# Column sums ahead of the values, token copies ahead of both, and a rearranged handover to the last stage

**Profile.** One profiled execution on the slowest core, in us unless ns is written; L12 is line 12 of the kernel. 1 busy time (PEld: TensorE's weight loads), 2 busy tenths in 40 slices (PEclk: granted clock), 3 DMA queues, 4 the chain that ended last, 5 costly groups with the idle time before them and its releaser, 6 DMA issues.

```text
span 5073.1 us, 39588 instructions
## 1 busy us (share of the span) xinstructions
PE 2972.2 (59%) x10488; PEld 808.5 (16%) x10622; DVE 4132.7 (81%) x4298; ACT 4710.3 (93%) x1261; POOL 3291.8 (65%) x1980
## 2 busy tenths in 40 slices
PE   5555545555555455565555656565655566466799
PEld 3001111111111000000011111111111111121344
DVE  5778898898889778777788787878888797878577
ACT  4999999999999999999999999999999999999521
POOL 3467777877787767666776677666766676667000
PEclk8667887887788766756678778697968778786899
DMA  2000000000000000000010001010100101010200
GB/s 94 5 7 22 23 26 27 23 29 18 29 23 25 30 11 11 11 7 6 13 30 31 32 27 38 10 46 10 48 17 26 37 27 37 7 49 2 85 33 13
DMA packets 98905, 132.71 MB, mean 26 GB/s; under 512 B 37095, under 2 KB 74614, under 8 KB 98743
## 3 DMA queue, kind: packets, MB, share of 16 engines
q1 hardware_dynamic: 97167, 127.55, 8.0%
q0 software_dynamic: 576, 2.10, 0.1%
q10 hardware_dynamic: 1000, 1.31, 0.1%
HBM read 98.82 MB, written 31.98 MB: 26 GB/s over the span
## 4 chain that ended last, share of the span: by engine, by line
ACT 56%; issue 17%; DVE 16%; PE 7%; DVEq 0%; DMA 0%; ACTq 0%; SPq 0%
ACT X L1631 15%; ACT X L1623 11%; ACT X L1615 9%; ACT X L1604 8%; ACT X L1651 8%; DVE ncol L1259 6%; DVE X L1247 4%; PE psum L1871 3%; ACT X L1647 2%; DVE X L1233 1%; ACT L1615 1%; PE psum L1079 1%; PE psum L1053 1%; PE psum L1094 1%; ACT L1628 1%
## 5 line engine op out<-in xcount | busy, mean ns | idle before, releaser
L1053 PE MATMUL psum<-stacks 128*128 128x512 bf16 x3962 | 1536.2, 477 | 909.5 <-DVE X L1247 490.5
L1520 POOL TENSOR_TENSOR X<-X 128x2048 f32<-128x2048 f32 x504 | 1797.4, 3601 | 101.3 <-DVE X L1233 101.3
L1247 DVE TENSOR_TENSOR X<-psum,X 128x1024 f32<-128x1024 f32 x1024 | 1180.7, 1217 | 324.8 <-ACT X L1615 312.4
L1079 PE MATMUL psum<-X,vp 128*32 128x512 f32 x4096 | 674.7, 822 | 1039.0 <-DVE vp L1272 1039.0
L1233 DVE TENSOR_SCALAR X<-psum 128x1024 f32<-128x1024 f32 x1024 | 1194.5, 1218 | 62.0 <-PE psum L1053 31.0
L1259 DVE TENSOR_REDUCE ncol<-X 128x4 f32<-128x8192 f32 x111 | 963.5, 8680 | 276.4 <-ACT X L1651 250.5
L1615 ACT ACTIVATE X<-X 128x4096 f32<-128x4096 f32 x256 | 904.9, 3606 | 0.7
L1623 ACT ACTIVATE X<-X 128x4096 f32<-128x4096 f32 (+2 forms) x192 | 871.7, 4603 | 28.2 <-DVE X L1247 28.1
L1604 ACT ACTIVATE X<-X,consts 128x10240 f32<-128x10240 f32 x126 | 889.7, 7108 | 0.0
L1631 ACT ACTIVATE X<-X,consts 128x15872 f32<-128x15872 f32 (+1 forms) x64 | 866.4, 13537 | 0.8
L1651 ACT ACTIVATE X<-X 128x7680 f32<-128x7680 f32 (+1 forms) x111 | 748.7, 6785 | 2.0
(11 more groups left out here) (213 smaller groups left out, 2029.1 us busy)
## 6 DMA issues: line engine op xcount, KB each, us to landing
V<-expert_w SPq DMA_DIRECT2D x64, 512.0 KB, 3.5
stacks<-qk_parts SPq DMA_DIRECT2D x256, 64.0 KB
stacks<-qk_parts SPq DMA_DIRECT2D x62, 192.0 KB
head_out<-evac SPq DMA_DIRECT2D x32, 256.0 KB, 2.0
qk_parts<-V SPq DMA_DIRECT2D x192, 32.0 KB, 1.6
qk_parts<-X SPq DMA_DIRECT2D x42, 128.0 KB, 2.0
expert_w<-u_t SPq DMA_DIRECT2D x17, 256.0 KB, 2.6
rows<-in_L_ffn_Wr_dram SPq DMA_DIRECT2D x16, 256.0 KB, 2.9
```

Of the source, the lines that this page charges most:

```text
L1053: return nc.tensor.matmul(dst, stacks[:, 1, buf, keys:keys + P], stacks[:, 0, buf, q0:q0 + n], start=True, stop=True)
L1079: mm = nc.tensor.matmul(ps_sum[32 * j:32 * j + 32, :], vp[:, i, :], X[:, m % 2, i, j * 512:(j + 1) * 512], start=(m % 2 == 0 and i == 0), ...
L1247: nc.vector.tensor_tensor(part, ps_cos[j % 2], part, ALU.mult).then_inc(cos_ok, 1)
L1520: nc.gpsimd.tensor_tensor(own, own, own, ALU.mult).then_inc(square_ok, 1)
```

**Old kernel.**

| what | value |
|---|---|
| time, median of 3 runs | 5073.23 us (5072.58 to 5076.3) |
| time of the profiled execution | 5075.29 us |
| its span | 5073.1 us |
| ACT busy | 4710.3 us (93%) |
| DVE busy | 4132.7 us (81%) |
| POOL busy | 3291.8 us (65%) |
| PE busy (matmul) | 2972.2 us (59%) |
| mean granted clock of PE, share of full speed | 0.766 |

**Computes.**

```python
x = L0_attn_x
def attn(x, w_qkv, b_qkv, w_out, b_out):
    qkv = x @ w_qkv.T + b_qkv
    q, k, v = ...            # per head; q and k scaled to length 1
    cos = jnp.einsum('bhsd,bhtd->bhst', q, k)
    g_dist = jnp.arccos(jnp.clip(cos, -1.0 + EPS, 1.0 - EPS))
    attn_score = (1.0 + g_dist) ** (-3.2)
    n_r = jnp.sum(attn_score, axis=-1)
    n_c = jnp.sum(attn_score, axis=-2)
    k_tilde = n_r[..., :, None] ** -1 * attn_score * n_c[..., None, :] ** -1
    probs = k_tilde / jnp.maximum(jnp.sum(k_tilde, axis=-1, keepdims=True), 1e-12)
    out = jnp.einsum('bhst,bhtd->bhsd', probs, v)
    return out @ w_out.T + b_out
def ffn(u, centroids, expert_biases, Wr, br, Ws, bs):
    s = softmax(u @ centroids.T + expert_biases)
    g = s kept at its 2 largest of 16, zero elsewhere
    routed = sum over e of g[e] * (u @ Wr[e].T + br[e])
    shared = (sum over 2 of u @ Ws[e].T + bs[e]) / 2
    return u + routed + shared
x = x + attn(layernorm(x)); x = x + ffn(layernorm(x))
```

**Modification.**

- In each block but the last, DVE now forms both sums of the block, then both sets of values; before, the first values stood between the two sums. The copies that belong to the token and weight work of the block before (`token_raw`, `weights`) stood behind the first values, and now stand ahead of both sums.
- In the last group of four blocks, the choice of experts (`side_work` of step 2) on DVE and PE moves from behind the next block's multiplications to ahead of them (on PE: behind `add`, ahead of the tiles 1 to 7 of `mult`).
- At the end, the four small DMAs of the last sums are issued ahead of the store of the head's rows, two by SP and two by ACT; the last part of `raw` goes by ACT too.
- In the last stage, the scales are formed in two parts, first for the first 128 queries, then for the rest; the waits of PE are moved to fit.

```diff
+        def chosen_early(k, m):
+            return isinstance(k, int) and k == LAST and m == 2
+        def last_sums(engine, a):
+            own, q = sum_halves[a]
+            for dst, row in sum_rows:
+                engine.dma_start(dst[own + 4 * (H - 1):own + 4 * H, :], evac[row:P:32, q]).then_inc(t_sums, 16)
...
                         hold(sp, sum_ok, head + 1)
+                        if ends(k, m):
+                            last_sums(sp, 0)
                         sp.dma_start(head_out[bass.ds(head, 1)].rearrange("o j r s -> (o j r) s"),
                                      evac[:, :]).then_inc(head_stored, 16)
-                        if ends(k, m):
-                            for dst, row in sum_rows:
-                                for own, q in sum_halves:
-                                    sp.dma_start(dst[own + 4 * (H - 1):own + 4 * H, :], evac[row:P:32, q]).then_inc(t_sums, 16)
-                            sp.dma_start(raw[P - HD:P, KC - 1, :], evac[0:HD, :]).then_inc(raw_in, 16)
...
# PE
                     for i in range(BT):
                         add(k, m, i)
+                    if chosen_early(k, m):
+                        side_work(k, m)
...
# DVE
-                def values(k, m, piece, beside):
+                def sums(k, m, piece, beside):
...
                         nc.vector.reduce_sum(ncol[:, a:b], X[:, m % 2, a:b, :], AX.X).then_inc(sums_ok, 1)
-                        dve.wait_ge(sums_ok, n * len(EXP_PIECES) + piece + 1)
+                def values(k, m, piece, beside):
...
+                    if not ends(k, m):
+                        dve.wait_ge(sums_ok, (n + 1) * len(EXP_PIECES))
                     wait(dve, sum_ps, (n - 1) * BT + b)
...
-                    for piece in range(len(LAST_PIECES if ends(k, m) else EXP_PIECES)):
-                        values(k, m, piece, beside)
-                        if piece == 0 and owed(k, m, beside):
-                            before = (k, m - 1) if m else (k - 1, 3)
-                            token_raw(*before)
-                            weights(*before)
+                    if owed(k, m, beside):
+                        before = (k, m - 1) if m else (k - 1, 3)
+                        token_raw(*before)
+                        weights(*before)
+                    if ends(k, m):
+                        for piece in range(len(LAST_PIECES)):
+                            sums(k, m, piece, beside)
+                            values(k, m, piece, beside)
+                    else:
+                        for piece in range(len(EXP_PIECES)):
+                            sums(k, m, piece, beside)
+                        for piece in range(len(EXP_PIECES)):
+                            values(k, m, piece, beside)
                     if beside == "weights":
                         token_norms(k, m)
+                    if chosen_early(k, m):
+                        side_work(k, m)
                     if has(k, m + 1):
                         for i in range(BT):
                             mult(k, m + 1, i)
...
# ACT, behind the last block
+                act.wait_ge(sum_ok, NH)
+                last_sums(act, 1)
+                act.dma_start(raw[P - HD:P, KC - 1, :], evac[0:HD, :]).then_inc(raw_in, 16)
...
# last stage, PE
                 for c in range(KC):
-                    for a in range(2):
-                        mm = nc.tensor.matmul(ps_scale[c][:, a * 256:(a + 1) * 256], sel[:, 2 * c + a, :], scl,
-                                              start=True, stop=True)
+                    mm = nc.tensor.matmul(ps_scale[c][:, 0:P], sel[:, 2 * c, :], scl[:, 0:P], start=True, stop=True)
+                mm.then_inc(sb_ps, 1)
+                def other_scales():
+                    pe.wait_ge(scale_ok, 2)
+                    for c in range(KC):
+                        nc.tensor.matmul(ps_scale[c][:, P:256], sel[:, 2 * c, :], scl[:, P:256], start=True, stop=True)
+                        mm = nc.tensor.matmul(ps_scale[c][:, 256:512], sel[:, 2 * c + 1, :], scl, start=True, stop=True)
                     mm.then_inc(sb_ps, 1)
-                pe.wait_ge(t_in, NC * 16)
...
                 y(0, 0)
-                pe.wait_ge(attn_ok, G)
+                other_scales()
                 u_rows(0, 0)
                 logits(0, 0)
+                pe.wait_ge(t_in, NC * 16)
+                pe.wait_ge(attn_ok, G)
...
# last stage, DVE
-                for j in range(G):
-                    scaled(0, j)
+                scales(slice(0, P))
+                scaled(0, 0)
+                scales(slice(P, 256))
                 residual(0, 0)
                 centred(0, 0)
+                for j in range(1, G):
+                    scaled(0, j)
```

More of the change, by code:

```diff
@@ L1195, in emit @@
                         clip(k, m + 2, 0)
-                    if beside == "tail" and not starts(k, m) and not ends(k, m):
+                    if beside == "tail" and not (starts(k, m) or ends(k, m) or chosen_early(k, m)):
                         side_work(k, m)
@@ L1259, in values @@
                         nc.vector.reduce_sum(ncol[:, a:b], X[:, m % 2, a:b, :], AX.X).then_inc(sums_ok, 1)
-                        dve.wait_ge(sums_ok, n * len(EXP_PIECES) + piece + 1)
+                def values(k, m, piece, beside):
+                    n = 4 * k + m
+                    a, b = (LAST_PIECES if ends(k, m) else EXP_PIECES)[piece]
+                    if not ends(k, m):
+                        dve.wait_ge(sums_ok, (n + 1) * len(EXP_PIECES))
                     wait(dve, sum_ps, (n - 1) * BT + b)
@@ L1481, in emit @@
                             steps[0] = SCALE_STEPS + (k - SIDE) * PAIR_STEPS
-                        side_work(k, m)
+                        if not chosen_early(k, m):
+                            side_work(k, m)
                     if starts(k, m):
@@ L1785, in _ @@
                     sp.dma_start(be_stack[i * NX:(i + 1) * NX, :], be_part[:, part, :]).then_inc(be_in, 16)
-                sp.wait_ge(scale_ok, 1)
+                sp.wait_ge(scale_ok, 2)
                 for own, q in sum_halves:
@@ L1953, in _, with scales @@
                 dve.wait_ge(t_sums, 128)
-                link(nc.vector.scalar_tensor_tensor(den, nrow, TINY, den, ALU.mult, ALU.max))
-                nc.vector.reciprocal(scl, den).then_inc(scale_ok, 1)
+                def scales(q):
+                    link(nc.vector.scalar_tensor_tensor(den[:, q], nrow[:, q], TINY, den[:, q], ALU.mult, ALU.max))
+                    nc.vector.reciprocal(scl[:, q], den[:, q]).then_inc(scale_ok, 1)
                 def scaled(k, j):
@@ L1963, in scaled @@
                     if isinstance(k, int) and k == 0:
-                        dve.wait_ge(sb_ps, KC)
+                        dve.wait_ge(sb_ps, 1 if j == 0 else 2)
                         for c in range(KC):
```

**Effect.**

| | before | after |
|---|---|---|
| time, median of four runs | 5073.86 us (5072.58 to 5076.3) | 5035.06 us (5033.2 to 5035.95) |
| span of the profiled execution | 5073.1 us | 5032.9 us |
| ACT busy | 4710.3 us | 4708.6 us |
| DVE busy | 4132.7 us | 4041.6 us |
| PE busy (matmul) | 2972.2 us | 2717.1 us |

A forecast was written before the change was run, and what follows sets the result against it. ACT was taken to set the time between first and last block, its only real waits being before Arctan in token blocks. Terms: 23 us there plus 4 at the end less 1 for early choice, 26 us; forecast 5047 us, range 5036 to 5064.

The forecast's parts named there:

- ACT's 26.9 us of waiting would come back, 22 to 26 us in all: Blocks with token work: ACT's waits before Arctan, 26.9 us, end as DVE's multiplications start sooner; 22 to 26 us back.
- the sum: Total of the predicted terms: 23 us from the blocks plus 4 at the end less 1 for early choice, 26 us.
- the danger that the prediction named: Adds in one stretch at PE's low clock, some 13 us against 7.12, cosines late; about 5120 us; chance of slower 0.09.
- the feared loss in some 50 blocks: If PE's clock stays low, Arctan waits 1.5 us in some 50 blocks; time about 5120 us.
- the copies (1.5 us) and the held product (2.7 us) add up against a wait of about 2 us: Token blocks: copies into DVE's idle time, product behind the second sum; together more than ACT's wait in some 13 blocks.
- POOL holds the product: Token blocks: DVE's product takes 2.98 us against 0.23 elsewhere; behind the second sum POOL frees it, about 2.7 us.
- the early choice of experts delays ACT by about 6 us, leaves the last products even and costs 0 to 2 us: Last group: choice waits on PE behind the adds, delays last multiplications and ACT about 6 us; 0 to 2 us lost.
- the handover saves 4 us: Kernel's end: small DMAs, shorter first reciprocal and first scale product, less what second scales take back; 4 us saved.
- The small DMAs: At the end of the kernel, the small DMAs save about 1 us.
- the first scales and their product: At the end: first reciprocal saves about 1 us of 1.76, first scale product about 3 us of 3.77.
- what the second part takes back: At the end: the second scales on PE take back some of the first scale product's saving; no separate size given.

**Why the prediction was right in direction and too small.**

The forecast was 5047 us, between 5036 and 5064, with 0.77 for faster; measured were 5035.06 us. The direction was right, the size was 12 us short, and the time lies just outside the range.

**Main cause.** In the blocks that carry token work, DVE started the multiplications about 2 us too late for ACT, which sets the time, because two things stood on DVE's path between the two sums: a product held up by POOL (2.98 us in place of 0.23) and the copies of the token work (about 1.5 us). Taking either off the path won most of what was to be had there. With the copies alone moved ahead of the sums the kernel took 5051.97 us, 22.8 us less than before, and ACT's wait before Arctan between 550 and 2400 us fell from 26.9 to 4.9 us; with the product alone taken from between the sums and the copies left there, it took 5051.68 us, also 22.8 us less, and the wait fell to 3.1 us. The full change took that wait to 0.0; the rest of its 38.8 us came from the last block and the handover to the last stage.

**That ACT's 26.9 us of waiting would come back, 22 to 26 us in all: right in size.** ACT is 27.0 us ahead at the end of block 63, where the sum had 23; 0.95 us of it is from ahead of the first block, which nothing here touches, so that part is luck. The waits stood in 15 blocks, 0.28 to 2.39 us each. Not all of the stretch won: ACT's wait between 2400 and 4580 us rose from 1.2 to 4.0 us, and 3.55 us of that is one block. There the danger that the prediction named came true once: that the adds, now one stretch behind both sums, run at the low clock and make PE late with the cosines of the next block's second tile. The timeline of that block after, PE and DVE:

```profile
2582.95 9.78 PE L1085 MATMUL psum<-X,vp 128*32 128x512 f32 x64 [18.06 <-DVE vp L1286]
```

```profile
2586.18 2.36 DVE L1255 TENSOR_TENSOR X<-psum,X 128x1024 f32<-128x1024 f32 x2 [2.93 <-ACT X L1639]
2593.31 15.93 DVE L1255 TENSOR_TENSOR X<-psum,X 128x1024 f32<-128x1024 f32 x14 [4.77 <-PE psum L1059]
```

The adds ran as one stretch from 2582.95 for 9.78 us, the granted clock was 0.50 in their first 5 us and 0.95 in the next 5, and the second tile came 4.77 us late. In the token blocks the stretch (9.49 us in one) ended by 1159.43, and DVE needed the second tile about 1160; the feared loss in some 50 blocks did not come. It came in small in the kernel with both sums first and the copies between them, where values and adds stand later: DVE waited 0.88 us for the second tile in the block looked at, and ACT 0.16 to 0.43 us in 12 blocks.

**That the copies (1.5 us) and the held product (2.7 us) add up against a wait of about 2 us: right that the wait caps them, wrong that it takes both.** Either one was nearly enough. With the copies moved and the product still held, the gain was 22.8 us; with both sums ahead of the values, so that the product was free, and the copies left between the sums, it was 22.8 us too. On top of the copies, the choice and the handover, the sums ahead gave about 3.4 us (38.8 against 35.4). And the sums ahead with the copies behind them made the kernel 16.7 us slower, since the copies release the load of the next token and DVE then stood 3.48 us waiting for it. So the order of sums and values is no gain in itself; it depends on where the copies stand, which the prediction did not see.

**That POOL holds the product: right.** Before, the product ended at 1160.66, 0.08 us behind the end of POOL's last square (eight squares from 1132.08, 28.50 us). After, POOL's squares ended at 1141.84, long before the product at 1149.66, and no product of the changed kernel takes more than 0.23 us. The Trainium skill, SBUF — State Buffer, section "Who interferes with whom", has it that a DVE instruction with two SBUF inputs contends with a GpSimd (POOL) instruction that reads SBUF, since its second input comes through a read interface that both share, and that the one that comes later waits until the first is done. The trace agrees: the product reads two SBUF operands and took 2.98 us under a square and 0.23 us without; the sums, with one SBUF operand, took 8.69 us beside the squares and 8.67 us without them (first and second sum of the same block before).

**That the early choice of experts delays ACT by about 6 us, leaves the last products even and costs 0 to 2 us: this step failed, in its sign.** The sum had -1 us for it; alone it made the kernel 5.2 us faster, and in the full change the last block gained 5.1 us. It had two errors. The delay was less than half of 6 us: counted from the last Exp of block 63, the multiplications start at 19.2 us before, at 21.6 after and at 21.8 with the choice alone, where the product is still held up for 2.83 us. That is 2.4 and 2.6 us late, of which ACT lost 1.11 and 1.47 us. And the products did not come out even: before, PE stood 5.09 us waiting for the gates, and the products then began at a granted clock of 0.50 (4722.8 to 4727.6 us); after, they followed the cosines at 1.00 with pauses of 0.53 us, and the same 68 matmuls took 28.49 in place of 30.88 us. Counted from the last Exp of block 63, they ended 5.9 us sooner. The last block then ended with ACT's Exp and half of the adds.

**That the handover saves 4 us: right in kind, half in size.** From the end of the adds to the first gate the kernel needed 29.3 us before and 21.0 after. The small DMAs gave 2.3 us (1 was forecast), the first scales and their product 3.6 us (about 3 were left in the forecast after what the second part takes back), and 2.5 us came behind that, from the first `y` to the first gate, for which the sum had no term. This is PE's clock. The chain there, before and then after (transposes, second `y`, first experts):

```profile
4782.87 0.68 PE psum L1845 x2
...
4785.17 2.00 PE psum L1836 x4
4787.17 6.24 PE psum L1871 x12
```

```profile
4745.07 0.49 PE psum L1876 x2
...
4746.75 1.06 PE psum L1867 x4
4747.81 5.15 PE psum L1902 x12
```

Before, PE stood idle 2.44 us ahead of the transposes, and its granted clock was 0.50 until 4787.2 us and 1.00 only from 4789.5. After, the second part of the scales ran on PE in that pause, and the clock was 1.00 from 4746.7 us, 6.3 us behind the first `y` in place of 11.1. So the second part took nothing back. DVE no longer scales the other three tiles ahead of the first one's residual, but that gave nothing: the residual starts 2.2 us behind `y` in both. That the filled pause is what raised the clock sooner is not shown: with the handover alone the clock was 1.00 from 4781.0 us, 4.3 us behind the first `y`, but 0.50 again from 4782.95 to 4785.0. Alone, the handover made the kernel 6.7 us faster.

With these in place of the forecast's 23, -1 and 4 us, 27.0 + 5.1 + 8.4 less 0.2 us in the last stage gives 40.3 us, which but for rounding is the 40.2 us between the two profiled spans. The choice of experts is the largest part of the miss, 6 us; the handover and the stretch of blocks make about 4 each.

**What to carry to other kernels.**

On the path to the engine that sets the time, two costs that together exceed the lateness are not two gains: removing either one can win nearly all (22.8 us each here), and only a run of each tells. Before an instruction is moved, look at what its completion releases: the copies here released a DMA whose latency the next long instruction had been hiding, and moving that instruction laid it bare (3.48 us of waiting in a block, and a kernel 16.7 us slower). A matrix engine that goes from one kind of work to the next without a pause can win in the work behind it as well: here the same 68 matmuls took 28.49 in place of 30.88 us, at a granted clock that had stayed up. Read the granted clock on both sides of the pause.

**What the runs showed of the hardware.**

A DVE product of 0.23 us can take as long as one of POOL's squares: up to 3.58 us before, with a mean of 1.11 us over the 52 products between 550 and 2400 us, and 0.225 us over the 52 of that stretch after; a square takes 3.60 us. With the handover alone, a small scalar_tensor_tensor of DVE on 128x128 elements took 1.67 us under an addition of POOL (2.34 us, from 4771.24) and 0.29 us where that addition came later.

PE's granted clock was 1.00 (2.4 GHz) while the cosines ran with pauses of 0.53 us, from 4710 to 4717.5 us before. Behind a pause of 5.09 us it was 0.50, the lower of its two levels (1.2 GHz), from 4722.8 to 4727.6 us, and 1.00 again from there to 4755 us.

In the last stage, PE's granted clock was 0.50 from 4773.8 to 4787.2 us before, with a pause of 2.44 us in it, and 1.00 from 4789.5 us. After, with that pause filled by eight short matmuls, it was 0.50 from 4738.5 to 4745.1 us and 1.00 from 4746.7.
